# Decoder layer on one core: stacked self scores, softmax two slots ahead, projections a row ahead, another beginning

## The chip, the cores and the metric

The kernel runs on one core of a Trainium2 chip. The metric is the device time of one execution in microseconds (us). Before the change the median of three runs is 853.41 us (852.83 to 853.52).

## What is computed

One decoder layer over 8 batch rows ("rows" below) of 128 tokens and width 512, in float32. Three residual steps follow one another:

```python
x = x + self_attention(layernorm(x))               # 32 query heads, 8 key/value heads, head width 16, rotary, causal
x = x + cross_attention(layernorm(x), ctx_4096)    # 32 query heads, 8 key/value heads, head width 128, rotary, masked
x = x + router_mix(layernorm(x))                   # 64 experts, best 8 by softmax, weighted sum of bias rows
```

In the self attention of one row: q = n @ Wq (128 x 512), k = n @ Wk and v = n @ Wv (128 x 128 each), rotary on q and k, scores = q k^T / 4 per head, causal mask, softmax, times v, and the 128 x 512 result @ Wo. In the cross attention the keys and values are ctx @ Wk and ctx @ Wv, 128 x 1024 each per row.

## The kernel before

Every engine runs its own list of instructions in order, and the lists are joined by semaphores. Products that need more precision than one fast pass (fp32r) are made of three: each operand is split into a high part (a cast to fp32r, on ScalarE) and a low part (the difference, on VectorE or GpSimd), and `product3` (L1188) adds high x low, high x high and low x high in a PSUM bank.

The kernel has a beginning (weights of the first stage come in and are split, L283 to L316), the self stage, the cross stage (8 groups of 8 slots, from L1391 on TensorE) and a short last stage with the router. The change touches the beginning and the self stage.

The self stage runs over 8 rows r, each with 8 slots u (64 slots n = 8r + u); a slot is the softmax of four heads. On TensorE a slot (L1270) is: transposes of the four probability tiles (`transpose_probs`, L1196), a share of the row's projections, in odd slots the product of eight heads' probabilities with v (L1315, 16 small matmuls), then `scores` for slot u + 2 (L1260). The projections in row r are: keys and values of the context (`make_kx` L1233, `make_vx` L1244: 12 matmuls of 128x512 for each half), the next row's q and k, v (`make_q`, `make_kv`), and the transposes in between. After slot 7 the output product of the row (L1330, four 128x512 products in plain float32) goes to bank 7, and VectorE adds it to X (`add_attention`, L893).

A score product contracts over all 128 partitions of qT, which hold eight groups of 16. So that only one group counts, the keys are spread: `kTz_h` (GpSimd, L407) and `kTz_l` (VectorE, L883) hold, for each of the eight groups, kT with the rows of the other groups set to zero, by a multiplication with `rows`. Scores of a slot are one `product3`, three fp32r matmuls of 128x512. The spreading for row r + 1 is done in slot 6 of row r, and the scores of slot 0 of row r + 1, at the end of slot 6, wait for it (`wait_for_row`, L1266).

The softmax of slot n: VectorE masks and takes the maximum (`mask_scores`, L804, four instructions with a read of the accumulator each), ScalarE takes the exponentials with their sums (L535), VectorE the reciprocals (L819), GpSimd multiplies (`normalise`, L389). In slot u these engines work on slot n + 1. ScalarE also copies out of PSUM: `take_probsT`, `take_qT`, `take_xnT`, `take_kxT`, `take_vx`, `take_attention`.

SyncE issues the transfers: in the beginning the weights one after another, all eight rows of X among them before the cross weights (L289); places in the on-chip memory that are reused make it wait (L292). In a row it loads the next context and stores the context's keys and values (L318). GpSimd issues eight indirect loads of rotary rows in the beginning (L384).

Of the kernel before, what the change touches and what calls it, by code (L numbers as in the profile page):

```python
# [14 lines left out]
P = 128  # L15
NB = 8
# [22 lines left out]
def decoder(nc, x, ctx, pos, mask, wq_s, wk_s, wv_s, wo_s, wq_x, wk_x, wv_x, wo_x,  # L39
            router_w, router_b, expert_b, c_ident, c_causal, c_rope_self, c_rope_cross, c_rows, out):  # L40
    k_dram = nc.dram_tensor("k_cross", (NG, XD, NB * P), F32, kind="Internal").ap()
    v_dram = nc.dram_tensor("v_cross", (NB, P, NG * XD), F32, kind="Internal").ap()

    with ExitStack() as whole:
# [51 lines left out]
        rows = one("rows", [P, NG])  # L96
# [18 lines left out]
        kT_h, kT_l = one("kT_h", [P, P], F32R), one("kT_l", [P, P])  # L115
        kTz_h, kTz_l = one("kTz_h", [P, NG, P], F32R), one("kTz_l", [P, NG, P], F32R)
# [63 lines left out]
        wo1_in, context_in, gathered, kv_in = sem("wo1_in"), sem("context_in"), sem("gathered"), sem("kv_in")  # L180
# [16 lines left out]
        kTz_hs, kTz_ls = sem("kTz_hs"), sem("kTz_ls")  # L197
# [34 lines left out]
        TURN_ROW = {2: 0, 3: 1, 4: 2, 5: 3, 6: 4, 7: 5}  # L232
        TURN_BANK = [7, 7, 7, 7, 7, 6, 5, 6]
        TABLE_ROWS = {2: (0, 2), 3: (2, 4), 4: (4, 6), 6: (6, 8)}
# [13 lines left out]
        def as_read(t):  # L248
# [15 lines left out]
                  wo1[:, 0:2, :], wo1[:, 2:4, :]]  # L264
# [8 lines left out]
        def loaded(k):  # L273

            return places[k % len(places)].rearrange("p i n -> p (i n)").rearrange("p (c n) -> p c n",
                                                                                   c=weights1[k][3])
# [5 lines left out]
        def _(sp):  # L282
# [13 lines left out]
            wait_for_split(sp, len(places))  # L296

            for g in range(NG):
                sp.dma_start(wo1[SD * g:SD * (g + 1), :, :],
# [3 lines left out]
            wait_for_split(sp, len(places) + 2)  # L303
# [14 lines left out]
            def row_stores(r, last):  # L318
                if not last:

                    sp.wait_ge(cxT_ps, ONE + r + 1)
                    sp.dma_start(cx[:], ctx[r + 1]).then_inc(context_in, 16)

# [6 lines left out]
            for r in range(NB - 1):  # L330
                row_stores(r, False)
            row_stores(NB - 1, True)
# [42 lines left out]
        def _(pool):  # L375
            for started in (qr_ready, kxr_ready, kTz_hs, prob_ready, q_ready, ring_l):
# [3 lines left out]
            pool.dma_start(rows[:], c_rows).then_inc(small_in, 16)  # L380
            pool.dma_start(causal[:], c_causal).then_inc(small_in, 16)
            nc.gpsimd.memset(vz[:], 0.0).then_inc(vz_zero, 1)
            pool.wait_ge(pos_ready, 1)
            for b in range(NB):  # L384
                pool.indirect_dma_start(out=rope_x[:, b, :], out_offset=None, in_=c_rope_cross,
                                        in_offset=bass.IndirectOffsetOnAxis(ap=posu[:, b:b + 1], axis=0))\
                    .then_inc(gathered, 16)
# [19 lines left out]
            def spread_keys_high(r):  # L407

                pool.wait_ge(kT_hs, ONE + r + 1)
                pool.wait_ge(s_ready, ONE + r * NU)  # L410
                nc.gpsimd.tensor_tensor(kTz_h[:], as_read(kT_h[:]).unsqueeze(1).to_broadcast([P, NG, P]),
                                        rows[:].unsqueeze(2).to_broadcast([P, NG, P]), ALU.mult).then_inc(kTz_hs, 1)

# [5 lines left out]
            def self_slot(r, u, last):  # L419
# [1172 lines left out]
```

## Time and profile before

| | us |
|---|---|
| median of three runs | 853.41 |
| the profiled execution's own time | 853.82 |
| its span, first to last instruction | 851.9 |
| beginning, up to the transposes of row 0, slot 0 | 35.5 |
| row 0, from there to the same point of row 1 | 40.0 |
| rows 1 to 6, each | 36.4 |
| row 7, up to the first product of the cross stage | 38.1 |
| cross stage and router | 520.2 |

The profile shows one execution. Busy time of an engine is the time in which it executed an instruction; a matmul's record is longer than its share of the engine, because the next starts before it ends, so costs on TensorE are read from the distance of starts, which the chain of waits shows as the length of a piece. A piece of that chain is what released the next one, or the instruction before it on the same engine. A row is taken here from its slot-0 transposes (L1199) to those of the next.

### The profile page before, as it was taken

The numbers are of one execution on the slowest core, as the hardware profiler recorded it, in microseconds if no ns is written. First come the engines' busy times: TensorE is split into PE (matmuls) and PEld (weight loads), VectorE is DVE, ScalarE is ACT, GpSimd is POOL, SyncE is SP. The second block draws the span as 40 slices with busy tenths as digits, with TensorE's granted clock in tenths as the row PEclk, the third lists the DMA queues.
The fourth block names the chain that finished last, engine by engine and source line by source line (L and its number), as shares of the span: only waits on it lengthen the run. The fifth ranks groups of instructions, "written<-read, shape, count | busy, mean of one in ns | idle before, by whom it ended". The sixth has DMA issues, their size and how long they took to land.

```text
span 851.9 us, 14722 instructions
## 1 busy us (share of the span) xinstructions
PE 793.5 (93%) x4440; PEld 633.5 (74%) x4440; DVE 573.5 (67%) x2002; ACT 433.4 (51%) x1451; POOL 393.7 (46%) x438
## 2 busy tenths in 40 slices
PE   4599999999999988799999999999999999999987
PEld 3476676867667665688888888888888888888773
DVE  5856565656546555767667777776776676777787
ACT  3665656666565595344444444444444444444642
POOL 5644443444444353655445555455554454554210
PEclk9599999999999999999999999999999999999999
DMA  9722102010110105030211211211211212100002
GB/s 306 186 59 63 50 15 63 1 63 26 38 63 1 50 1 172 28 110 26 88 38 38 87 38 29 85 38 38 87 38 34 79 38 87 37 13 11 5 1 99
DMA packets 49373, 49.63 MB, mean 58 GB/s; under 512 B 2672, under 2 KB 37632, under 8 KB 49296
## 3 DMA queue, kind: packets, MB, share of 16 engines
q1 hardware_dynamic: 48784, 47.56, 18.2%
q0 software_dynamic: 512, 1.14, 0.4%
q8 instruction: 37, 0.61, 0.3%
q14 instruction: 40, 0.33, 0.1%
HBM read 38.20 MB, written 10.49 MB: 57 GB/s over the span
## 4 chain that ended last, share of the span: by engine, by line
PE 82%; DVE 8%; ACT 3%; issue 3%; POOL 2%; DMA 1%; SPq 1%; DVEq 0%; ACTq 0%
PE bank L1191 12%; PE bank L1193 12%; PE bank L1192 11%; PE bank L1477 7%; PE bank L1473 7%; PE bank L1474 7%; PE bank L1413 6%; PE bank L1199 6%; PE bank L1330 3%; PE bank L1315 2%; DVE kTz_l L886 2%; PE bank L1179 2%; PE bank L1506 2%; PE bank L1504 2%; PE bank L1503 2%
## 5 line engine op out<-in xcount | busy, mean ns | idle before, releaser
L394 POOL TENSOR_TENSOR probs<-exps,rsums 128x256 f32<-128x256 f32 x256 | 162.1, 645 | 182.6 <-DVE rsums L819 178.4
L535 ACT ACTIVATE exps<-neg_scores,neg_max 128x128 f32<-128x128 f32 x512 | 199.2, 393 | 17.3 <-DVE neg_max L811 16.4
L732 ACT CAST pT_h<-bank 128x512 fp32r<-128x512 f32 x64 | 37.4, 585 | 137.1 <-PE bank L1199 137.1
L1191 PE MATMUL bank<-xn2T_l,wq_h 128*128 128x512 f32 x256 | 105.1, 411 | 1.5 <-DVE X L895 0.8
L1473 PE MATMUL bank<-wo_l,oT_h 128*128 128x512 f32 x256 | 100.4, 392 | 0.3 <-issue 0.3
L1193 PE MATMUL bank<-xn2T_h,wq_l 128*128 128x512 f32 x256 | 100.1, 391 | 0.0
L1192 PE MATMUL bank<-xn2T_h,wq_h 128*128 128x512 f32 x256 | 99.9, 390 | 0.0
L1474 PE MATMUL bank<-wo_h,oT_h 128*128 128x512 f32 x256 | 99.7, 389 | 0.0
L535 ACT ACTIVATION_READ_ACCUMULATOR exps<-neg_scores,neg_max 128x1 f32 x512 | 97.3, 190 | 0.0
L819 DVE RECIPROCAL rsums<-sums 128x2 f32<-128x2 f32 x256 | 35.5, 160 | 91.3 <-ACT exps L535 89.1
L736 ACT CAST oT_h<-bank 128x512 fp32r<-128x512 f32 x64 | 37.7, 589 | 114.3 <-PE bank L1506 114.3
L468 POOL TENSOR_TENSOR Q<-ra,rb 128x512 f32<-128x512 f32 x64 | 84.1, 1313 | 17.9 <-DVE rb L1006 17.8
L1199 PEld LDWEIGHTS bank<-ident,probs 128*128 128x128 f32 x512 | 61.9, 141 | 38.6 <-issue 26.6
L1199 PE MATMUL bank<-ident,probs 128*128 128x128 f32 x512 | 77.9, 275 | 12.2 <-POOL probs L394 11.4
L455 POOL TENSOR_TENSOR wq_l<-ring,wq_h 128x512 fp32r<-128x512 f32 x32 | 41.2, 1288 | 94.2 <-ACT wq_h L664 94.2
L455 POOL TENSOR_TENSOR wo_l<-ring,wo_h 128x512 fp32r<-128x512 f32 x32 | 41.2, 1287 | 86.0 <-ACT wo_h L664 86.0
L544 ACT COPY probsT<-bank 128x512 f32<-128x512 f32 x64 | 37.6, 587 | 81.0 <-PE bank L1199 81.0
L1004 DVE TENSOR_TENSOR ra<-bank,table 128x512 f32<-128x512 f32 x64 | 44.3, 692 | 44.1 <-PE bank L1193 44.0
L811 DVE CUSTOM_DVE_ANT_0 neg_scores<-bank,causal 128x128 f32<-128x128 f32 x256 | 58.8, 286 | 20.1 <-PE bank L1193 20.1
L834 DVE TENSOR_TENSOR oT_l<-bank,oT_h 128x512 fp32r<-128x512 f32 x64 | 44.3, 692 | 41.5 <-ACT oT_h L736 41.3
L1413 PE MATMUL bank<-k_g,Q 128*128 128x128 f32 x512 | 67.8, 275 | 1.5 <-POOL Q L468 1.5
L1477 PE MATMUL bank<-wo_h,oT_l 128*128 128x512 f32 x256 | 68.8, 391 | 0.0
(174 smaller groups left out, 1753.3 us busy)
## 6 DMA issues: line engine op xcount, KB each, us to landing
ring<-in_L_xattn_Wq SPq DMA_DIRECT2D x32, 256.0 KB, 2.8
ring<-in_L_xattn_Wo SPq DMA_DIRECT2D x32, 256.0 KB, 2.6
k_cross<-kxT SPq DMA_DIRECT2D x8, 512.0 KB, 3.2
v_cross<-vx SPq DMA_DIRECT2D x8, 512.0 KB, 2.6
k_g<-k_cross SPq DMA_DIRECT2D x8, 512.0 KB, 4.1
v_in<-v_cross SPq DMA_DIRECT2D x8, 512.0 KB, 5.6
X<-in_x SPq DMA_DIRECT2D x8, 256.0 KB, 8.4
cx<-in_ctx SPq DMA_DIRECT2D x8, 256.0 KB, 2.8
```

The lines of the kernel that those rows point to most:

```text
L394: nc.gpsimd.tensor_tensor(probs[:, i, h], exps[:, i, h], rsums[:, i, h].unsqueeze(2).to_broadcast([P, UH // 2, P]), ALU.mult)\
L455: nc.gpsimd.tensor_tensor(to, piece, as_read(high), ALU.subtract).then_inc(ring_l, 1)
L468: nc.gpsimd.tensor_tensor(Q[:, head, half * HALF_TOK:(half + 1) * HALF_TOK], ra[:, i], rb[:, i], ALU.add).then_inc(q_ready, 1)
L535: last = nc.scalar.activation(exps[:, i, h, :], neg_scores[:, i, h, :], ACT.Exp, bias=neg_max[:, i, h:h + 1], scale=-1.0, accum_out=sums[: ...
L1191: nc.tensor.matmul(ps, a_h, b_l, start=(first and t == 0), stop=False)
L1192: nc.tensor.matmul(ps, a_h, b_h, start=False, stop=False)
L1193: last = nc.tensor.matmul(ps, a_l, b_h, start=False, stop=(final and t == len(terms) - 1))
L1199: last = nc.tensor.transpose(ps[:, h * P:(h + 1) * P], probs[:, i, h, :], ident[:])
L1413: last = nc.tensor.matmul(bank[2 + b % 2][:, h * P:(h + 1) * P], Q[:, h, b * P:(b + 1) * P], k_g[:, i, b * P:(b + 1) * P], start=True, sto ...
L1473: nc.tensor.matmul(bank[7][:], oT_h[:, h, :], wo_l[:, i, h, :], start=(h == 0), stop=False)
L1474: nc.tensor.matmul(bank[7][:], oT_h[:, h, :], wo_h[:, i, h, :], start=False, stop=False)
L1477: last = nc.tensor.matmul(bank[7][:], oT_l[:, h, :], wo_h[:, i, h, :], start=False, stop=(h == GH - 1))
```

## The change

- Scores. `q_stack` (for each chunk c of two groups: 32 partitions of q high, 32 of q low, 32 of q high again) and `k_stack` (k high, k high, k low at the same partitions, each of two groups in columns of its own, zeros elsewhere) turn the three passes into one: a slot's scores are two matmuls of 128x256. The stacks are built by DMA through DRAM: per row four stores of the split parts (`split_out`), six loads into `k_stack` (two buffers) and two times three into `q_stack`. `kTz_h`, `kTz_l`, `rows` and their two multiplications are gone; two memsets of the stacks come in the beginning.
- Softmax. In slot u VectorE, ScalarE and GpSimd work on slot n + 2, not n + 1; the scores of slot n + 2 are issued first in the slot, and the product with v for the slots before comes in the next even slot.
- Projections. q and x transposes for row r + 2 are made in row r, k and v of r + 1 in slot 0, `make_kx` and `make_vx` are cut into halves over slots, `make_vx(.., 0)` uses bank 7. The output product of row r (now in bank 4) is in slot 1 of row r + 1.
- Beginning. X rows 3 to 7 are loaded after the weights, into which places the last key and value weights go first; the context of row 0 comes later, gathers 1 to 7 move into row 0; q, k and v of row 1 and the first `make_kx` are made before slot 0; some matmuls on `ident` (`keep_busy`) fill waits.
- Row 7 has an order of its own (`last_row_slot`), with the transposes of the cross stage's input in slots 5 to 7 and behind.

The diff, cut to its core:

```diff
+        q_stack = one("q_stack", [P, NG // 2, GH, P], F32R)
+        k_stack = one("k_stack", [P, 2, NG // 2, 2 * P], F32R)
+        Q_PARTS, K_PARTS, PART = (0, 1, 0), (0, 0, 1), 2 * SD
 # SyncE, beginning
-            sp.dma_start(cx[:], ctx[0]).then_inc(context_in, 16)
                 if k == SELF_W:
-                    for b in range(1, NB):
+                    sp.dma_start(cx[:], ctx[0]).then_inc(context_in, 16)
+                    for b in (1, 2):
                         sp.dma_start(X[:, b, :], x[b]).then_inc(x_in[b], 16)
-                if k >= len(places):
-                    wait_for_split(sp, k - len(places) + 1)
+                if k >= 9:
+                    wait_for_split(sp, k - 8)
...
+            def split_out(r):
+                for part, (high_or_low, ready) in enumerate(((kT_h, kT_hs), (kT_l, kT_ls))):
+                    sp.wait_ge(ready, ONE + r + 1)
+                    sp.dma_start(k_split[part], as_read(high_or_low[:])).then_inc(k_out, 16)
+                for part, (high_or_low, ready) in enumerate(((qT_h, qT_hs), (qT_l, qT_ls))):
+                    sp.wait_ge(ready, ONE + r + 1)
+                    sp.dma_start(q_split[part], as_read(high_or_low[:]).rearrange("p j t -> p (j t)")).then_inc(q_out, 16)
+            def stack_keys(r):
+                sp.wait_ge(k_out, 32 * (r + 1))
+                sp.wait_ge(s_ready, ONE + max(r - 1, 0) * NU)
+                for part, of in enumerate(K_PARTS):
+                    for e in range(2):
+                        a = part * PART + e * SD
+                        sp.dma_start(as_read(k_stack[a:a + SD, r % 2, :, e * P:(e + 1) * P]),
+                                     k_split[of].rearrange("(c e d) t -> e d c t", e=2, d=SD)[e])\
+                            .then_inc(k_stack_in, 16)
+            def stack_queries(r, i):
+                sp.wait_ge(q_out, 32 * (r + 1))
+                if r:
+                    sp.wait_ge(s_ready, ONE + (r - 1) * NU + 4 * i + 4)
+                for part, of in enumerate(Q_PARTS):
+                    sp.dma_start(as_read(q_stack[part * PART:(part + 1) * PART, :, 2 * i:2 * i + 2, :]), ...)
...
+            wait_for_split(sp, 10)
+            for b in range(3, NB):
+                sp.dma_start(X[:, b, :], x[b]).then_inc(x_in[b], 16)
 # SyncE, in a row
+                    split_out(r + 1)
+                    stack_keys(r + 1)
+                    stack_queries(r + 1, 0)
+                    stack_queries(r + 1, 1)
 # GpSimd, in a slot
-                if u == 6 and not last:
-                    spread_keys_high(r + 1)
-                if not last or u + 1 < NU:
-                    normalise((u + 1) % 2, n + 1, n)
-                if u < 2:
-                    cross_key_sum(r, u)
+                for i, at in enumerate((1, 3) if r == NB - 1 else (3, 4)):
+                    if u == at:
+                        cross_key_sum(r, i)
+                if n + 2 < SLOTS:
+                    normalise(u % 2, n + 2, n + 1)
 # VectorE, row 0
+                    if r == 0 and u < 3:
+                        split_low1(range(8 + u, 9 + u))
+                    if r == 0 and u in (1, 2, 3, 4, 5):
+                        first_statistics(range(u + 2, u + 3))
 # TensorE
-                product3(bank[u % 2][:], [(qT_h[:, j, :], qT_l[:, j, :], kTz_h[:, g, :], kTz_l[:, g, :])])\
-                    .then_inc(s_ready, 1)
+                for b in range(2):
+                    c = 2 * half + b
+                    last = nc.tensor.matmul(bank[u % 2][:, b * 2 * P:(b + 1) * 2 * P], q_stack[:, c, j, :],
+                                            k_stack[:, r % 2, c, :], start=True, stop=True)
+                last.then_inc(s_ready, 1)
...
+            def self_slot(r, u):
+                softmax_to_values(r, u)        # scores of n + 2, transposes of n, in even slots the product with v
+                if u == 0 and r:
+                    make_kv(r + 1)
+                    make_kx(r, 0, range(0, 2))
+                if u == 1 and r:
+                    self_output(r - 1)
+                if u == 2:
+                    turn_k(r + 1)
+                    turn_q(r + 1)
+                    if r:
+                        make_kx(r, 0, range(2, EC))
+                if u == 3:
+                    make_kx(r, 1)
+                if u == 4:
+                    turn_kx(r, 0)
+                    make_vx(r, 0)
+                if u == 5:
+                    turn_kx(r, 1)
+                    make_vx(r, 1, range(0, 2))
+                if u == 6:
+                    make_vx(r, 1, range(2, EC))
+                    if r + 2 < NB:
+                        turn_x(r + 2)
+                    turn_context(r + 1)
+                if u == 7 and r + 2 < NB:
+                    make_q(r + 2)
```

## Rows read from the trace of the kernel before

**Rows 1.** Page, parts 1 and 2: busy time by engine; GB/s in 40 slices

```profile
PE 793.5 (93%) x4440; PEld 633.5 (74%) x4440; DVE 573.5 (67%) x2002; ACT 433.4 (51%) x1451; POOL 393.7 (46%) x438
...
GB/s 306 186 59 63 50 15 63 1 63 26 38 63 1 50 1 172 28 110 26 88 38 38 87 38 29 85 38 38 87 38 34 79 38 87 37 13 11 5 1 99
```

**Rows 2.** Stretches: length, busy PE, PEld, DVE, ACT, POOL, then clock, DMA share, GB/s

```profile
35.47:75.46 39.99, 36.74 (x223) 26.81 (x224) 22.94 (x102) 23.99 (x86) 18.57 (x21) 0.95 0.44 90
148.17:184.55 36.38, 34.40 (x223) 25.29 (x222) 21.16 (x105) 22.11 (x84) 15.51 (x20) 1.00 0.11 37
293.64:331.69 38.05, 32.24 (x222) 23.56 (x220) 21.39 (x91) 30.12 (x91) 17.40 (x20) 1.00 0.09 29
331.69:851.90 520.21, 504.65 (x2628) 421.47 (x2628) 377.40 (x1136) 230.26 (x740) 242.40 (x254) 1.00 0.17 53
```

**Rows 3.** Chain of waits in row 3: start us, length us, what

```profile
148.17 0.44 PE bank L1199 x4
148.84 0.23 PE bank L1192
...
161.72 0.12 PE bank L1192
...
163.47 0.57 PE bank L1315 x16
164.04 0.43 PE bank L1191
```

**Rows 4.** Chain of waits at the end of row 3

```profile
173.83 2.15 DVE kTz_l L886
...
176.80 1.20 POOL probs L394 x2
...
178.79 0.59 ACT probsT L544
...
180.98 3.56 PE bank L1330 x8
```

**Rows 5.** Groups of instructions in row 3 (ScalarE, VectorE, GpSimd): busy us, mean ns, idle

```profile
L535 ACT ACTIVATE exps<-neg_scores,neg_max 128x128 f32<-128x128 f32 x32 | 12.4, 393 | 0.3 <-DVE neg_max L811 0.2
L811 DVE CUSTOM_DVE_ANT_0 neg_scores<-bank,causal 128x128 f32<-128x128 f32 x33 | 7.6, 286 | 2.8 <-PE bank L1193 2.8
L826 DVE TENSOR_TENSOR kxa<-bank,rope_x 128x512 f32<-128x512 f32 x2 | 1.4, 692 | 0.7 <-PE bank L1193 0.7
L394 POOL TENSOR_TENSOR probs<-exps,rsums 128x256 f32<-128x256 f32 x16 | 9.7, 613 | 17.4 <-DVE rsums L819 16.9
L417 POOL TENSOR_TENSOR kxr<-kxa,kxb 128x512 f32<-128x512 f32 x2 | 2.6, 1292 | 2.1 <-DVE kxb L829 2.1
```

**Rows 6.** Page, part 6, DMA issues: KB each, median us from issue to landing

```profile
k_cross<-kxT SPq DMA_DIRECT2D x8, 512.0 KB, 3.2
...
cx<-in_ctx SPq DMA_DIRECT2D x8, 256.0 KB, 2.8
```

**Rows 7.** DMA view and timeline of SyncE: small loads, and issue times

```profile
wo<-in_L_attn_Wo SPq DMA_DIRECT2D x8, 128.0 KB, 4.8
...
33.95 3.61 SPq L299 DMA_DIRECT2D wo<-in_L_attn_Wo  x8
...
63.40 0.37 SPq L325 DMA_DIRECT2D k_cross<-kxT  x1
```

**Rows 8.** Chain of waits in the beginning

```profile
9.94 12.21 DMA kxr<-in_L_xattn_Wk
```

**Rows 9.** Timeline of the beginning: statistics and a weight split on VectorE

```profile
13.86 1.87 DVE L938 BATCH_NORM_STATS2 stats<-X 128x6 f32<-128x512 f32 x3
...
38.84 1.21 DVE L834 TENSOR_TENSOR wv_l<-ring,wv_h 128x1024 fp32r<-128x1024 f32 x1
```

**Rows 10.** Stretches of the beginning: as rows 2, with the granted clock

```profile
28.00:35.50 7.50, 2.92 (x7) 1.87 (x7) 6.86 (x21) 4.27 (x11) 6.20 (x5) 0.50 0.28 90
...
41.00:44.00 3.00, 3.00 (x17) 2.47 (x16) 3.00 (x6) 0.59 (x1) 0.00 (x0) 1.00 1.17 172
```

More of the change, by code:

```diff
@@ L95, in decoder @@
         rope_s = one("rope_s", [P, 2 * SD])
-        rows = one("rows", [P, NG])
         posi = one("posi", [P, NB], I32)
@@ L674, in take_xn2T, with take_table @@
                                bank[TURN_BANK[b]][:].rearrange("p (c t) -> p c t", c=EC)).then_inc(xn2T_hs, 1)
-            for u in range(1, NU):
-                self_slot(NB - 1, u, True)
-                if u == 1:
+            def take_table(a, z):
+                act.wait_ge(tab_ps, z // 2)
+                nc.scalar.copy(table[:, :, a * P:z * P], bank[6][:].rearrange("p (i t) -> p i t", i=2))\
+                    .then_inc(tab_ready, 1)
+            for u in range(NU):
+                self_slot(NB - 1, u)
+                if u == 3:
                     load_table(ACT.Sqrt)
@@ new lines, in values @@
+            def values(n):
+                r, j = n // NU, (n % NU) // 2
+                pe.wait_ge(pT_ready, ONE + n + 2)
+                if j == 0:
+                    pe.wait_ge(v_ready, ONE + r + 1)
+                    pe.wait_ge(x1_ready, ONE + r)
+                for half in range(2):
+                    for i in range(UH):
+                        at = half * GH * VW + i * VW
+                        done = nc.tensor.matmul(bank[4][i * VW:(i + 1) * VW, j * P:(j + 1) * P], vz[:, at:at + VW],
+                                                probsT[:, half, i, :], start=(half == 0), stop=(half == 1))
+                    done.then_inc(av_done, 1)
@@ L1271, in self_slot, with self_output, softmax_to_values @@
+            def self_output(r):
+                pe.wait_ge(wo1_in, 16 * NG)
+                pe.wait_ge(at_ready, ONE + r + 1)
+                for j in range(GH):
+                    done = nc.tensor.matmul(bank[4][:], atT[:, j, :], wo1[:, j, :], start=(j == 0), stop=(j == GH - 1))
+                done.then_inc(o_ps, 1)
+            def softmax_to_values(r, u):
                 n = r * NU + u
-                pe.wait_ge(pT_ready, ONE + r * NU + max(u - 1, 0))
+                if n + 2 < SLOTS:
+                    pe.wait_ge(masked, ONE + 2 * n + 2)
+                    scores((n + 2) // NU, (n + 2) % NU)
+                pe.wait_ge(pT_ready, ONE + max(n - 1, 0))
@@ L1300, in self_slot @@
                 if u == 6:
[L1301 to L1302 removed]
+                    make_vx(r, 1, range(2, EC))
+                    if r + 2 < NB:
+                        turn_x(r + 2)
                     turn_context(r + 1)
[L1304 to L1318 removed]
@@ L1319, in self_slot @@
-                if not last or u + 2 < NU:
-                    pe.wait_ge(masked, ONE + 2 * n + 2)
-                    if u == 6:
-                        wait_for_row(r + 1)
-                    scores((u + 2) % NU)
-                if u == 7:
-                    pe.wait_ge(wo1_in, 16 * NG)
-                    pe.wait_ge(at_ready, ONE + r + 1)
-                    if last:
-                        pe.wait_ge(xn2T_ls, 5)
-                    for j in range(GH):
-                        done = nc.tensor.matmul(bank[7][:], atT[:, j, :], wo1[:, j, :], start=(j == 0),
-                                                stop=(j == GH - 1))
-                    done.then_inc(o_ps, 1)
@@ L1334, in _, with keep_busy @@
-            pe.wait_ge(ident_in, 16)
-            turn_context(0)
-            turn_x(0, 0)
+                if u == 7 and r + 2 < NB:
+                    make_q(r + 2)
+            def keep_busy(n):
+                for _ in range(n):
+                    nc.tensor.matmul(bank[3][:, 0:P], ident[:], ident[:], start=True, stop=True)
+            pe.wait_ge(ident_in, 16)
+            keep_busy(7)
+            turn_x(0)
+            keep_busy(10)
+            wait_for_split(pe, 1)
+            make_q(0, range(0, 2))
```

505 lines of the change are left out of this document (265 added, 240 removed).

## The prediction, made before the changed kernel ran

> **What bounds the kernel now.** I read the busy shares first: TensorE is busy 93% of the span, no other engine over 67% [rows 1]. Then the stretches [rows 2], because a share over 852 us mixes stages. The cross stage (520.2 us) is not touched, so its time stays unless it starts in another state. The change works on the first 331.7 us: a beginning of 35.5, row 0 of 40.0, six rows of 36.4 that repeat to 0.03 us, and row 7 of 38.1. In a middle row TensorE is busy 34.40 of 36.38 us, VectorE 21.2, ScalarE 22.1, GpSimd 15.5 [rows 2]: TensorE bounds the row, and it is idle 1.98 us. The chain of waits then says what a piece of TensorE work costs (distance of starts, not length of records): 0.23 us for an fp32r matmul of 512 columns, 0.12 for one of 256, 0.44 for four transposes, 0.57 for the 16 products with v, and 0.43 rather than 0.23 for an fp32r matmul right behind those [rows 3]. At the end of the row it shows where the idle time is: TensorE waits for the spreading of the keys on VectorE (2.15 us), then for the normalising and the copy that this pushed back, before the output product of 3.56 us [rows 4].
>
> **The change part by part.**
>
> *Scores.* Three matmuls of 512 become two of 256: 3 x 0.23 = 0.69 becomes 2 x 0.12 = 0.24, 0.45 us less for each slot [rows 3]. The extra 0.20 behind a block of plain-float32 work stays, it only falls on another matmul. The products with k and v, the same 256 columns, run at 0.12 with a new weight load for each, so the weight load doesn't hide the gain. Eight slots: 3.6 us per row, all on TensorE, which bounds the row.
>
> *Spreading.* Both multiplications go. The stall of 1.98 us per row goes with them, if the stacks arrive in time. VectorE falls to about 19, GpSimd to about 13.6 us per row, ScalarE stays at 22.1. A middle row then has 36.38 - 3.6 - 1.98 = 30.8 us of TensorE work and nothing else near it.
>
> *The transfers in place of it.* They start with q low, the last thing split, on VectorE at the end of slot 3: in that slot it does the masks (four of 0.29 that overlap a little, 0.9 us), the context rotation (0.69 and two of half that size, 1.4), the reciprocals, then q low [rows 5]. From there in SyncE's order: the store of q low (issue 0.37 [rows 7], landing between 2.8 and 3.2 for bigger ones [rows 6], taken 2.6 for 256 KB without waiting), and in its shadow the six key loads, each 0.37 to 0.45 of issue (3.61 for eight small loads [rows 7]), 2.2 to 2.7 in all, although the key parts were stored long ago. Then three query loads, 1.2 us of issue, and the landing of the last, taken 2.6 (bounds: 1.9, under any 256 KB load, to 4.8, which small loads in a burst took [rows 7]). Sum 0.4 + 2.6 + 1.2 + 2.6 - 0.3 = 6.5 us (5.4 to 9.5). The first score of the next row opens slot 6. TensorE's work from the end of slot 3 to there is slot 4 (0.24 + 0.44 + 0.57 + 0.44 + 12 x 0.23 = 4.5) and slot 5 (0.24 + 0.44 + 0.44 + 6 x 0.23 = 2.5), 7.0 us, and q low can end up to 1.3 us into slot 4, as VectorE runs behind. So the cover is about used up: I take 0.3 us of wait per row, bounds 0 and 3. The second half of the queries has eight slots. On SyncE the store of the context keys, of the values and the next context load stand behind these 16 issues; each has slots to spare.
>
> The Trainium skill (DMA: Bandwidth & Descriptors, Anatomy of one DMA) gives a fixed cost of about 2.0 us for a transfer, most of it the receipt of the write, heaviest into HBM. No row before shows one of these small transfers alone. With 2.0 for both landings, an estimate from that page, the sum would be 1.2 us shorter and the wait of 0.3 us gone, 2 us over the kernel; the sum goes by the rows.
>
> *Softmax two slots ahead.* Chain of one slot: masks 0.9, exponentials 4 x 0.39 = 1.6, reciprocals, normalising 1.2 [rows 4, 5], about 4.2 us, against two slots of 3.8 on average. It is covered in the middle rows. What is left are short waits where slots are uneven: the product with v in slot 2 waits until VectorE has read the output product out of bank 4 (0.7 us behind 0.7 of other work); the turned keys of slot 4 wait for GpSimd, which sums them (1.3 [rows 5]) behind a rotation late in slot 3; the q product in slot 7 waits for ScalarE, which in slots 5 and 6 has 0.6 + 1.6 + 1.2 = 3.4 us against 2.5 and 3.5 of TensorE. Each is 0 to 0.4 us; I take 0.2 together. Middle row: 30.8 + 0.3 + 0.2 = **31.3 us** (30.3 to 34), six of them 187.8 against 218.2: 30.4 less.
>
> *Beginning.* Loads in front of the last key weights fall by five rows of X (1.25 MB), which were in the 12.21 us from issue to landing of one of them [rows 8]. q and k of row 0 come about 3 us sooner. But their stacks go through the same queue, behind the value weights that are now in it, some 6.7 MB in all, near 24 us at the 306 GB/s of the first slice [rows 1]: stores land near 25, issues and loads bring the stacks at 30.5, and the first masks start at 31.0, where before they started at 30.55. The last key split stands behind the masks on VectorE and ends near 34; the first context product (2.8 us, before it stood behind slot 0) and then slot 0: transposes at 37.6 against 35.5. Two memsets on GpSimd lie beside the loads.
>
> *Row 0.* TensorE's part falls to 30.8 - 1.4 - 2.8 - 3.6 = 23 us, since k and v of row 1, a context half and an output product are elsewhere. VectorE gets it instead: 19 less 1.7, plus three splits of 1.2 to 1.6, plus five statistics of 0.8 [rows 9], plus one wait that is new: in slot 1 it wants X row 3, and SyncE issues that load only when VectorE's split just ahead is done, so it stands for a whole landing, 2.8 to 3.3 us [rows 6], with masks, k low and rotations of the next slots behind it. That makes 29 us of VectorE, 34 with the chain through ScalarE and GpSimd at both ends. Row 1's transposes: 37.6 + 34.4 = 72.0 (66 to 78) against 75.5: **3.5 us less**.
>
> *Row 7.* 38.05, plus the output product of row 6 (3.56), minus six scores of 0.45: 38.9. Its end is a chain over ScalarE (30.1 busy before [rows 2], a block of exponentials a slot), with two more turned rows and a table behind the last slot: plus 1. **40.0 us, 2.0 more** (38.5 to 42).
>
> *Sum.* 853.82 of the profiled execution (span 851.9 and 1.9 around it) - 30.4 - 3.5 + 2.0 = 821.9; the median of the runs is 0.4 lower, so **821.5 us**. Own range 814 to 829.
>
> **The rivals.**
>
> *Late stacks.* Two round trips through DRAM by 16 issues from one queue take 2 us more than the cover in every row. For it: the sum has no reserve, and burst loads took 4.8 [rows 7]. Against it: the queue is idle (DMA share 0.11 [rows 2]). Seven rows x 2 = 14: 835 us.
>
> *Late stacks, slower.* The same mechanism in the scores that open slot 6 turns the result over when it costs 32 / 7 = 4.6 us a row, a round trip of some 11 us and not 6.5. At 5 us a row: 856. A load that lands after 7 and a store after 5 would do it; no row of the idle queue comes near.
>
> *Bad start.* TensorE waits for VectorE in row 0 and falls to the lower clock. The granted clock was 0.50 (1.2 GHz) from 28 to 35.5 us, where TensorE had been busy 2.92 of 7.5 us, and 1.00 (2.4 GHz) after it had worked without a gap [rows 10]. Row 0's projections (some 40 matmuls of 512) at the lower level cost 0.2 more each, 8 us, half of it hidden behind VectorE; with the stall of X row 3 drawn out, T(row 1) comes at 80: 829.5.
> The Trainium skill (TensorE: Matmul & The Clock Gate, HAM oscillation) has a matmul loop that waits for transfers fall back to the low clock each time; the trace agrees for 28 to 35.5 us, and in row 0 it would be this rival.
>
> *Everything covered.* No new waits, rows of 30.3, row 1 at 68: 821.5 - 6 - 4 = 811.
>
> *The scores don't get cheaper.* If a 256-column pair costs as much as three passes (the weight load bound them), only the stall goes: 6 x 3.6 + 3 = 24 less gain, 846. The 0.12 of rows 3 speak against it.
>
> **How the numbers follow.** Forecast 0.60, everything covered 0.13, late stacks 0.12, bad start 0.11, scores not cheaper 0.02, slower by late stacks 0.02. The range 809 to 835 leaves out the last two and the tails. A measurement of this kernel can tell about 0.2% from no change; faster by more 0.97, within 0.01, slower 0.02.
>
> **What the changed profile would show.** Right: slot-0 transposes 31.3 us apart in rows 1 to 6; TensorE busy near 30.5 of it; scores at 0.12 us apart; hardly a wait of the first score in slot 6; VectorE idle about 3 us in row 0 before the statistics of X row 3; row 1 at 72; the cross stage again 520 us. Wrong: waits for `k_stack` or `q_stack` of over 1 us a row, a clock under 1.00 after 45 us, ScalarE without gaps in slots 5 to 7, or a row over 33 us.

## The result, and the profile after

| | before | after | prediction |
|---|---|---|---|
| median of the runs, us | 853.46 (4 runs, 852.83 to 854.24) | 840.64 (4 runs, 836.40 to 843.78) | 821.5 (809 to 835) |
| ratio | 1 | 0.984 [0.981, 0.988] | 0.963 |
| profiled execution, us (span) | 853.8 (851.9) | 841.66 (839.7) | 821.9 (820.0) |

The change makes the kernel faster, by 12.8 us and not by 32. The direction is right and the time lies above the range. The four runs of the changed kernel lie up to 7.4 us apart; all stretches below are of the one profiled execution, which took 841.66.

The stretches are those of [rows 2], between the slot-0 transposes of two rows. The windows of the kernel after, in order: row 0, row 1, row 2 (rows 3 and 4 are like it, 31.3 and 31.4), row 5, row 6, row 7 up to the first cross product, and the cross stage. Columns are length, busy time and count of TensorE, its weight loads, VectorE, ScalarE and GpSimd, then the granted clock, the DMA share and GB/s.

```profile
39.95:82.22 42.27, 28.20 (x167) 22.06 (x166) 25.25 (x109) 23.73 (x80) 20.88 (x23) 0.80 0.51 140
82.22:118.35 36.13, 31.58 (x215) 24.57 (x214) 19.46 (x105) 23.85 (x94) 15.54 (x22) 0.95 0.28 87
118.35:149.71 31.36, 30.02 (x215) 23.38 (x214) 18.44 (x102) 21.77 (x84) 13.66 (x20) 1.00 0.32 95
212.43:246.66 34.23, 31.46 (x216) 24.36 (x214) 18.45 (x102) 21.78 (x84) 13.63 (x20) 0.95 0.29 88
246.66:274.61 27.95, 26.68 (x199) 20.64 (x198) 16.08 (x90) 19.07 (x74) 12.48 (x18) 1.00 0.35 108
274.61:317.85 43.24, 36.01 (x238) 26.31 (x237) 23.61 (x98) 31.54 (x96) 16.04 (x20) 0.92 0.11 37
317.85:839.70 521.85, 506.87 (x2628) 422.92 (x2628) 377.28 (x1136) 230.31 (x740) 242.21 (x254) 0.99 0.17 53
```

| us | before | forecast | after | after less forecast |
|---|---|---|---|---|
| start of row 0 | 35.5 | 37.6 | 39.95 | +2.4 |
| row 0 | 39.8 | 34.4 | 42.3 | +7.9 |
| row 1 | 36.4 | 31.3 | 36.1 | +4.8 |
| rows 2, 3, 4, each | 36.4 | 31.3 | 31.4 | +0.1 |
| row 5 | 36.4 | 31.3 | 34.2 | +2.9 |
| rows 6 and 7 | 74.6 | 71.3 | 71.2 | -0.1 |
| cross stage | 520.2 | 520.2 | 521.85 | +1.65 |
| span | 851.9 | 820.0 | 839.7 | +19.7 |

So the middle row came out as worked out, to 0.1 us. The miss lies elsewhere: the start with row 0 (10.2), row 1 (4.8), row 5 (2.9), the cross stage (1.65).

**Row 0.** In the timeline of TensorE (start, duration, operation, in brackets the idle time before it and what ended it) three waits stand in this row:

```profile
44.80 0.63 PE L1279 MATMUL bank<-ident,probs 128*128 128x128 f32 x4 [3.23 <-POOL probs L450]
52.77 0.80 PE L1271 MATMUL bank<-wk_l,cxT_h 128*128 128x512 f32 x1 [3.10 <-DVE kT_l L901]
71.32 0.77 PE L1362 MATMUL bank<-k_stack,q_stack 128*128 128x256 f32 x2 [5.74 <-DMA q_stack<-q_split]
```

The longest is the first score of row 1. The chain of waits that leads to it (start, length, what):

```profile
47.99 2.61 DMA X<-in_x
...
55.18 0.38 SPq L357
...
57.92 1.17 SPq L305
...
59.14 4.72 DMA k_split<-kT_l
67.53 3.65 DMA q_stack<-q_split
...
71.32 0.77 PE bank L1362 x2
```

VectorE waits 2.61 us for X row 3 and therefore ends the value split (`wv_l`) late. SyncE has waited for that split, and only then issues the four ring loads (L357, 1 MB: the first weights of the cross stage, into a ring of four places), the context load, and behind them the parts of k. The store of k low is in flight beside the ring loads and lands after 4.72 us, and the stack loads take 3.65. Behind the wait the clock is low, and the work of the late row runs slower as well. A window of the kernel after:

```profile
70.00:75.00 5.00, 3.68 (x25) 2.78 (x26) 0.93 (x8) 1.35 (x6) 0.00 (x0) 0.54 0.71 184
```

**Row 1.** The chain and the timeline of VectorE show a wait for the last of the seven table gathers, which GpSimd now issues one a slot. Twenty us later one of the six key loads takes 1.36 us to issue where the others take 0.43, and the first score of slot 6 waits 0.99 us:

```profile
84.88 3.54 DMA rope_x<-in_c_rope_cross,posu
...
104.96 1.36 SPq L317
```
```profile
88.54 0.29 DVE L878 CUSTOM_DVE_ANT_0 neg_scores<-bank,causal 128x128 f32<-128x128 f32 x1 [4.42 <-DMA rope_x<-in_c_rope_cross,posu]
```

**Row 5.** The chain shows an issue of SyncE of 1.43 us where the others of its kind take 0.43, the wait that comes of it (1.90 us in the timeline of TensorE), and matmuls 0.43 us apart behind it where 0.23 is their distance at the full clock [rows 3]:

```profile
231.83 1.43 SPq L327
...
233.78 3.00 DMA q_stack<-q_split
...
236.91 0.48 PE bank L1362 x2
...
240.08 0.43 PE bank L1273
```

**The middle row.** All waits of TensorE in row 3, where [rows 4] had one long chain of them:

```profile
158.71 0.65 PE L1376 MATMUL bank<-probsT,vz 128*32 128x128 f32 x16 [0.20 <-DVE X L956]
166.39 0.66 PE L1259 MATMUL bank<-ident,kxr 128*128 128x128 f32 x4 [0.28 <-POOL kxr L466]
172.80 0.48 PE L1362 MATMUL bank<-k_stack,q_stack 128*128 128x256 f32 x2 [0.51 <-DMA q_stack<-q_split]
177.81 0.47 PE L1271 MATMUL bank<-wq_l,xnT_h 128*128 128x512 f32 x1 [0.38 <-DVE xnT_l L901]
```

### The profile page after: what moved, and what is told of

It reads as the page before. It is cut to its first block, busy times and chain, and to the rows that moved or that the text cites. A ratio compares the mean times of both kernels' runs of the same rounds, so it can differ in the third digit from the quotient of the medians.

```text
span 839.7 us, 14856 instructions
## 1 busy us (share of the span) xinstructions
PE 778.9 (93%) x4440; PEld 635.9 (76%) x4440; DVE 553.6 (66%) x1995; ACT 433.9 (52%) x1456; POOL 379.5 (45%) x431
## 4 chain that ended last, share of the span: by engine, by line
PE 71%; DVE 9%; ACT 6%; DMA 6%; SPq 4%; issue 3%; POOL 0%; ACTq 0%; DVEq 0%
PE bank L1271 9%; PE bank L1273 9%; PE bank L1272 9%; PE bank L1598 7%; PE bank L1602 7%; PE bank L1599 7%; PE bank L1538 7%; PE bank L1279 4%; ACT exps L582 3%; PE bank L1385 3%; DMA q_stack<-q_split 3%; SPq L317 3%; PE bank L1631 2%; PE bank L1629 2%; PE bank L1628 2%
## 5 line engine op out<-in xcount | busy, mean ns | idle before, releaser
L803 ACT CAST oT_h<-bank 128x512 fp32r<-128x512 f32 x64 | 37.6, 587 | 114.8 <-PE bank L1631 114.8
L878 DVE CUSTOM_DVE_ANT_0 neg_scores<-bank,causal 128x128 f32<-128x128 f32 x256 | 58.8, 286 | 42.3 <-PE bank L1362 37.3
L886 DVE RECIPROCAL rsums<-sums 128x2 f32<-128x2 f32 x256 | 36.1, 160 | 70.2 <-ACT exps L582 67.7
L502 POOL TENSOR_TENSOR wo_l<-ring,wo_h 128x512 fp32r<-128x512 f32 x32 | 41.2, 1287 | 86.1 <-ACT wo_h L724 86.1
L591 ACT COPY probsT<-bank 128x512 f32<-128x512 f32 x64 | 37.4, 585 | 68.9 <-PE bank L1376 42.4
```

Source lines behind the costliest of these rows:

```text
L502: nc.gpsimd.tensor_tensor(to, piece, as_read(high), ALU.subtract).then_inc(ring_l, 1)
```

## The experiments

The theory: the middle row is as predicted, and each miss is an order that can be changed by itself, namely the place of the ring loads (row 0), the place of the wait for the gathers (row 1), and the keys that stand between q low and its stack (the thin cover, row 5 above all). The rivals: the round trips through DRAM are slow whatever the order; a wait that is taken away only moves; what the middle row gained isn't owed to the scores. Edits are to the changed kernel unless something else is said. The first four runs had one profiled execution each beside a kernel before of 855.4 us, so they are read by the stretches of their traces, as is e8; e5 to e7 have four runs each. The stretches of the table go by the starts of records and lie up to 0.2 us beside those of the windows. A difference of the whole span between two of the kernels with a single profiled execution says little by itself, as the changed kernel's own runs lie up to 7.4 us apart; a stretch in which a named wait goes says more.

| us | start | row 0 | row 1 | row 2 | row 3 | row 4 | row 5 | row 6 | row 7 | cross stage | span |
|---|---|---|---|---|---|---|---|---|---|---|---|
| after | 39.8 | 42.3 | 36.1 | 31.4 | 31.3 | 31.4 | 34.2 | 28.0 | 43.4 | 521.9 | 839.7 |
| e1, wait for the gathers later | 39.3 | 39.7 | 32.3 | 31.4 | 31.4 | 31.4 | 33.5 | 27.9 | 43.7 | 520.1 | 830.7 |
| e2, ring loads later | 39.3 | 35.2 | 39.5 | 31.3 | 31.6 | 31.7 | 34.2 | 27.9 | 43.9 | 520.1 | 834.7 |
| e3, keys before q | 42.1 | 43.2 | 36.3 | 30.6 | 30.6 | 31.4 | 31.0 | 27.1 | 42.4 | 520.7 | 835.6 |
| e4, scores three times | 39.4 | 41.9 | 35.2 | 33.4 | 33.4 | 33.4 | 33.4 | 30.0 | 42.3 | 521.3 | 843.5 |
| e5, the edits of e1, e2, e3 | 41.2 | 35.0 | 31.0 | 30.6 | 30.8 | 30.7 | 30.6 | 27.1 | 42.8 | 523.0 | 823.0 |
| e6, and statistics later | 42.2 | 35.8 | 30.9 | 30.6 | 30.6 | 31.7 | 30.6 | 27.1 | 43.2 | 521.3 | 824.1 |
| e7, and filler matmuls | 40.9 | 35.5 | 30.7 | 30.7 | 30.6 | 30.6 | 30.6 | 27.3 | 42.9 | 523.0 | 822.9 |
| e8, before with two score matmuls | 33.6 | 40.2 | 37.0 | 35.8 | 36.6 | 37.0 | 35.8 | 36.6 | 38.5 | 521.4 | 852.5 |

**e1: the wait for the gathers later.** VectorE waits for the tables where it first needs the last of them, not three slots before.

```diff
                     if r == 0 and u == 7:
                         invert_spread(2, 3, NB)
+                    if r == 1 and u == 2:
                         dve.wait_ge(gathered, 16 * (NB - 1))
```

> VectorE's wait for the seven gathered rotary rows is moved from the end of slot 7 of row 0 to the end of slot 2 of row 1, before the first use. Theory: in the changed kernel this wait holds VectorE for 4.4 us at 84 us, and that is why row 1 takes 36.1 us and not 31.4. Then row 1 (slot-0 transposes of row 1 to those of row 2) falls to 31.4 to 32.5 us and the kernel by 4 to 5 us, to about 836. Rival: row 1 is long because ScalarE loads its function tables in slot 6 of row 0 and the low clock of 70 to 78 us has put everything behind; then the 4.4 us turn up as another wait and row 1 stays above 34.5.

Measured: row 1 takes 32.3 instead of 36.1 us, and the window of the row shows the full clock:

```profile
79.00:111.30 32.30, 30.00 (x216) 23.42 (x215) 19.07 (x105) 23.94 (x94) 15.38 (x22) 1.00 0.32 97
```

The wait was the cause of 3.8 us of row 1. It did not move: what is left over a middle row, 0.9 us, is a longer wait for the query stack (1.42 us against 0.51), as here too the six key loads in front took 3.59 us to issue and not 2.74. Row 0 is 2.6 us shorter here though nothing in it is changed: with the ring loads in their old place it was 39.7 to 43.2 us in four kernels, so only differences above that spread say something of row 0.

**e2: the ring loads later.** SyncE waits for the value split and issues the four ring loads behind row 1's stacks.

```diff
-            wait_for_split(sp, VALUE_W)
-            for u in range(RING):
-                cross_weights(0, u)
             for r in range(NB):
                 row_transfers(r)
+                if r == 0:
+                    wait_for_split(sp, VALUE_W)
+                    for u in range(RING):
+                        cross_weights(0, u)
```

> SyncE's wait for the last value weights and the four loads of cross weights (1 MB) are moved behind the transfers of row 1's stacks; they are needed only in row 7. Theory: in row 0 the stores of k and q for row 1 stand behind these loads in the transfer queue (k low lands 4.7 us after its issue, 1.9 in other rows), so the first scores of row 1 wait 5.7 us, and TensorE goes to the lower clock behind that wait. Then k low lands within 2.5 us, the wait falls to 0 to 2 us, and the slot-0 transposes of row 1 come at 75 to 78 us, not 82.2: 4 to 7 us off the kernel. Rival: VectorE, late by the wait for X row 3, sets the time of q low and so the stacks; then the wait falls by less than 2 us and row 1 starts after 80.

Measured: row 0 takes 35.2 us, 4.5 under the lowest of the four with the old place. The timeline of SyncE and that of TensorE: k low now goes out at 52.46 instead of 59.1, and the first score of row 1 waits 0.51 instead of 5.74 us.

```profile
52.46 0.33 SPq L305 DMA_DIRECT2D k_split<-kT_l  x1
...
59.22 2.72 SPq L317 DMA_DIRECT2D k_stack<-k_split  x6
```
```profile
65.80 0.47 PE L1362 MATMUL bank<-k_stack,q_stack 128*128 128x256 f32 x2 [0.51 <-DMA q_stack<-q_split]
```

So the round trip isn't slow by itself; what stood in front of it was. The run moves two things at once, SyncE's wait with its issues and the 1 MB beside the stores, and doesn't say which share each has. Part of the gain goes back in row 1, 39.5 instead of 36.1. The last gather is issued as much earlier as the row is (77.31 us against 84.88), but the four ring loads now go out just ahead of it, and it lands after 5.86 us and not after 3.54; VectorE waits 6.74 us for it. From the timeline of SyncE and the chain:

```profile
77.22 2.57 SPq L356 DMA_DIRECT2D ring<-in_L_xattn_Wq  x4
...
77.31 5.86 DMA rope_x<-in_c_rope_cross,posu
```

**e3: the keys before q.** The six key loads are issued as soon as both parts of k are stored, in front of the stores of q.

```diff
                     sp.dma_start(k_split[part], as_read(high_or_low[:])).then_inc(k_out, 16)
+                stack_keys(r)
                 for part, (high_or_low, ready) in enumerate(((qT_h, qT_hs), (qT_l, qT_ls))):
...
             split_out(0)
-            stack_keys(0)
...
                     split_out(r + 1)
-                    stack_keys(r + 1)
```

> In every row the six loads into the key stack are issued right behind the two key stores, before SyncE waits for q high and q low. Theory: in the middle rows the path from q low to the last query load goes through the issue of the six key loads (2.7 us), which takes 0.7 us more than the landing of q low that they were meant to be hidden by; then the wait of the scores for the query stack in slot 6 (0.65 us in most rows, 1.9 in one) goes, rows 2 to 4 fall from 31.36 to 30.6 to 30.9 us, and row 0 by about 1 us: 4 to 6 us off the kernel. Rival: with the wait gone the next one takes its place (the x parts in slot 7 wait for ScalarE), and rows stay at 31.2 or more.

Measured: rows 2 and 3 take 30.6 us, 0.7 less, and no wait for the stacks is left in them. Row 5 takes 31.0 instead of 34.2. There SyncE has a slow issue again (3.83 us for six), but the wait is 0.16 us. The timelines of SyncE and TensorE in row 5:

```profile
232.71 3.83 SPq L328 DMA_DIRECT2D q_stack<-q_split  x6
```
```profile
237.28 0.48 PE L1361 MATMUL bank<-k_stack,q_stack 128*128 128x256 f32 x2 [0.16 <-DMA q_stack<-q_split]
```

So the thin cover of the stacks was the cause of row 5, and the six key issues were 2.7 us of the path. Row 4 takes 31.4 us: there the slow issue (3.84 us for six) falls among the key loads, in front of the stores of q, and 0.61 us of wait comes back. The forecast 1 us off row 0 didn't come, and rows 0 and 1 stay about as long as they were, as these have other causes. The order has a price in the beginning, where the stores of q now stand behind key loads that wait for k to land: TensorE waits 6.32 us for the first query stack, not 3.66, and row 0 starts at 42.1 instead of 39.8.

**e4: the scores three times.** Each of the two score matmuls is issued three times, so that TensorE has about the work of the three old ones (0.71 us a slot in the chain below, 3 x 0.23 before) in the new order.

```diff
-                for b in range(2):
+                for b in (0, 1, 0, 1, 0, 1):
```

> The changed kernel with each slot's two score matmuls issued three times (six of 128x256, the same result written three times): TensorE's score work is again that of before, 0.7 us a slot, with stacks and all other parts of the change. Theory of the prediction: TensorE bounds the middle rows, so each row gets longer by 8 x 0.47 = 3.7 us less the wait for the query stack (0.65 us) that this covers: 34.4 (34.0 to 35.1) in place of 31.36, and six rows 18 us, kernel 855 to 862. Rival: the rows are bounded by the chain over SyncE and the softmax engines, and TensorE has room: rows stay under 33 us.

Measured: rows of 33.35 us, in which TensorE never waits. A window of row 3, 0.05 us shorter than the row, and the scores in the chain:

```profile
149.90:183.20 33.30, 33.30 (x247) 27.18 (x246) 18.64 (x102) 21.80 (x84) 13.72 (x19) 1.00 0.30 90
```
```profile
154.05 0.71 PE bank L1362 x6
```

That is less than the 34.4 expected, and the rival (under 33) isn't borne out either. This parts the gain of a row, 5.0 us: 36.4 to 33.35 (3.0) is the new order with the full score work, 33.35 to 31.4 (2.0) the cheaper scores. The 3.0 are the 2.0 us of idle time, which are gone, and 1.0 us less of TensorE's work (34.40 to 33.35). "The new order" is the spreading that is gone, the second softmax slot and the moved projections together; no run parts them. The work of the scores falls by 33.35 - 30.02 = 3.3 us, of which 1.3 turn into idle time, since TensorE now catches up with the others.

**e8: the kernel before with two score matmuls.** The edit is to the kernel before: only the product of the high parts is left, as two matmuls of 256 columns; the products with the low parts are left out. So its scores cost what the changed kernel's cost, with the spreading and the one-slot softmax as before.

```diff
-                product3(bank[u % 2][:], [(qT_h[:, j, :], qT_l[:, j, :], kTz_h[:, g, :], kTz_l[:, g, :])])\
-                    .then_inc(s_ready, 1)
+                for b in range(2):
+                    keys = kTz_h[:, g, :][:, 2 * b:2 * b + 2, :]
+                    last = nc.tensor.matmul(bank[u % 2][:, b * 2 * P:(b + 1) * 2 * P], qT_h[:, j, :], keys,
+                                            start=True, stop=True)
+                last.then_inc(s_ready, 1)
```

> The kernel before, with each slot's scores as two matmuls of 128x256 of the high parts alone (the products with a low part are left out; all splitting and spreading still runs). Theory: the term for the scores is 0.45 us a slot, 3.6 us a row, and the stall at the end of the row, where scores wait for the spreading (1.98 us), stays or grows a little: rows of 32.8 us (32.5 to 33.5) in place of 36.37, kernel 820 to 826 with row 0 and row 7. Rival, after e4_triple, where 3.7 us more of scores made a row only 2.0 longer: part of the saved work turns into waits here too, and rows stay at 33.8 or more.

Measured: 854.32 us beside 853.32 of the kernel before (852.66 to 856.5): no gain. TensorE is busy 31.4 us of 35.8 in a row at the full clock, so 3.0 us of work are saved and the row gets 0.6 shorter; other rows take up to 37.0 at 0.95. The windows of two rows, and three of the waits of TensorE in the second of them (it has 4.1 us of them in all):

```profile
110.80:146.60 35.80, 31.40 (x215) 23.47 (x214) 21.23 (x102) 22.21 (x84) 15.44 (x20) 1.00 0.12 37
183.20:220.20 37.00, 32.88 (x215) 24.23 (x213) 21.40 (x103) 22.22 (x84) 15.43 (x20) 0.95 0.12 37
```
```profile
200.14 0.63 PE L1199 MATMUL bank<-ident,probs 128*128 128x128 f32 x4 [1.01 <-POOL probs L394]
207.80 0.63 PE L1199 MATMUL bank<-ident,probs 128*128 128x128 f32 x4 [0.62 <-POOL probs L394]
...
211.56 0.47 PE L1265 MATMUL bank<-kTz_h,qT_h 128*128 128x256 f32 x2 [1.04 <-DVE kTz_l L886]
```

The place of the wait at 207.80 in the kernel before:

```profile
173.03 0.63 PE L1199 MATMUL bank<-ident,probs 128*128 128x128 f32 x4 [0.17 <-POOL probs L394]
```

The first two waits are for normalised probabilities, before the spreading of this row begins at 207.6 us; the third is for the spreading itself. So most of the saved work turns into waits, and the lower clock takes the rest. Cheap scores in the old order gain nothing; e4 and e8 together say that the order comes first. That the second softmax slot is the part of the order that does it fits the waits for the probabilities, but it is argued: e8 keeps the spreading too, and no run has one without the other.

**e5: all three edits.**

> The three edits of the first runs together in the changed kernel: gathered rows waited for in row 1, cross weights behind row 1's stacks, key loads issued before the wait for q. Theory: they are three separate delays (row 1: 3.9 us; row 0: 7.1; each middle row 0.8, and the low clock behind one long wait of row 4, 2.9), so the gains add: row 0 34.5 to 35.5 us, row 1 31 to 32, rows 2 to 5 30.6 to 31.0, kernel 820 to 825. Rival: with the cross weights moved, their loads meet the gathers and the stores of row 0 and row 1 keeps a wait of 2 us or more; kernel 826 to 830.

Measured: 825.02 us (823.76 to 826.35), ratio to the kernel before 0.966 [0.962, 0.969]; 15.6 us under the changed kernel. The gains of the rows add: row 0 is 35.0, row 1 31.0, rows 2 to 5 30.6 to 30.8, and so does the price of e3: row 0 starts at 41.2. The windows of rows 0 and 1:

```profile
41.20:76.20 35.00, 25.45 (x168) 20.00 (x167) 25.25 (x109) 23.57 (x79) 20.92 (x24) 0.85 0.55 143
76.20:107.20 31.00, 29.94 (x215) 23.32 (x214) 18.98 (x105) 23.88 (x94) 15.31 (x22) 1.00 0.44 135
```

**e6: the statistics a slot later.** The wait for X row 3 stands in slot 1 of row 0; here, on top of e5, the statistics come a slot later.

```diff
-                    if r == 0 and u in (1, 2, 3, 4, 5):
-                        first_statistics(range(u + 2, u + 3))
+                    if r == 0 and u in (2, 3, 4, 5):
+                        first_statistics(range(u + 1, u + 2))
+                    if r == 0 and u == 5:
+                        first_statistics(range(7, 8))
```

> As e5_three, and VectorE takes the statistics of X rows 3 to 7 one slot later each (rows 6 and 7 both in slot 5). Theory: VectorE then no longer stands for the landing of X row 3 (2.7 us at 48 us, with the masks of slot 4 and k low behind it, for which the context product of slot 3 waits 3.1 us), and row 0 gets 2 to 3 us shorter than in e5_three. Rival: row 0 is VectorE's sum of work or the chain of its softmax, and the wait only moves: less than 1 us.

Measured: 826.26 us (824.96 to 826.79), no gain over e5. VectorE no longer waits for X row 3, and the wait of TensorE for k low (3.11 us in e5) is gone. But there are shorter waits further on, the longest for the query stack of row 1 (0.69 us in e5), and row 0 takes 35.8 us. That wait in the timeline of TensorE, and a piece of the chain that leads to it:

```profile
68.38 0.48 PE L1364 MATMUL bank<-k_stack,q_stack 128*128 128x256 f32 x2 [2.54 <-DMA q_stack<-q_split]
```
```profile
53.72 5.40 DMA k_split<-kT_l
```

Here the rival is right that the wait only moves, though not by VectorE's chain: k low goes out 0.5 us earlier than in e5, but behind the five loads of X (1.25 MB, issued from 50.46 us on), and its store takes 5.40 us to land. So the wait has moved into the transfers.

**e7: filler matmuls in the beginning.** On top of e6, matmuls that nobody reads fill the waits before the first scores and before the first context product, to keep the clock up.

```diff
             make_kv(1)
+            keep_busy(14)
             for u in range(2):
                 scores(0, u)
+            keep_busy(11)
             wait_for_split(pe, KEY_W)
```

> As e6_four, and idle matmuls on the identity fill TensorE's two waits before slot 0 (3.7 us for the stacks, 2.6 us for the last key split). Theory: these waits put TensorE on the lower clock, where the first context product's 12 matmuls take 0.43 us each and not 0.23, and row 0 starts cold; then slot 0's transposes come 2.4 us sooner and row 0's matmuls up to 55 us run at 0.23, 1 to 2 us more: 3 to 4 us off in all. Rival: the clock falls all the same between 41 and 53 us, where TensorE waits for VectorE and GpSimd, and row 0 is bounded by these; 2.4 us at most, or nothing if slot 0 waits for the softmax.

Measured: 825.22 us (822.57 to 825.77), not to be told from e5 or e6. Row 0 starts at 40.9 instead of 42.2, as the first context product runs at the full clock. Its 12 matmuls take 2.9 us and not 5.3, so the clock gives 2.4 us; 1.2 of them are lost, as the first scores come 0.6 us later than in e6 and the second filler ends 0.6 us after the key split. The first filler was too small (14 last 3.29 us and leave a wait of 3.46 behind them), and from 45 to 55 us the clock is low again, with other waits there:

```profile
45.00:50.00 5.00, 3.44 (x29) 2.61 (x30) 4.71 (x25) 3.87 (x16) 4.47 (x5) 0.68 0.14 16
```

What is left in the beginning is 1.3 us, less than the spread of the runs.

## Where the prediction was right and where it failed

*Middle row: right in sum, and partly by luck, as two terms were off against each other.* Forecast 30.8 of TensorE's work + 0.3 + 0.2 of waits = 31.3, measured 31.36. The work is 30.02: the new order took out 1.0 us that weren't reckoned, while the scores took out 3.3 and not 3.6 (e4). The waits are 0.20 + 0.28 + 0.51 + 0.38 = 1.4. The wait for the stacks was put at 0.3 (bounds 0 and 3) and is 0.5 in a common row; the path from q low behaved as worked out. Its rows in the chain of row 2:

```profile
134.51 0.32 SPq L308
...
137.75 0.37 SPq L327
...
138.63 2.67 DMA q_stack<-q_split
```

From the issue of the store to the landing of the last load (141.30) are 6.8 us, where 6.5 were forecast.

The Trainium skill (DMA: Bandwidth & Descriptors, Anatomy of one DMA) has about 2.0 us of fixed cost, for transfers that GpSimd issues; these are issued by SyncE. For the parts' stores and the key loads the profile after agrees (next fence, KB and us to landing), for the query loads not; the store's landing was hidden behind the six key issues, so the estimate of the prediction by that page, no wait at all, did not come true.

```profile
q_stack<-q_split SPq DMA_DIRECT2D x48, 128.0 KB, 2.8
```
```profile
q_split<-qT_l SPq DMA_DIRECT2D x8, 256.0 KB, 2.0
k_stack<-k_split SPq DMA_DIRECT2D x48, 32.0 KB, 1.9
```

*How the gain of the row was put together: in part otherwise.* The sum booked 3.6 us for the scores and 2.0 for the stall, less 0.5 of new waits. e4 shows 3.0 us without cheaper scores, the 2.0 of the stall and 1.0 of work that the sum didn't have, and 2.0 for the scores behind it: 3.3 of work, of which 1.3 turn into idle time. e8 shows no gain for cheaper scores in the old order. The prediction called the second slot a cover ("4.2 us against two slots of 3.8") and took savings of TensorE as the row's own; e8 shows that they were not, as long as the order stayed.

*Row 0: the step that failed most, 7.9 us.* The wait of VectorE for X row 3 was nearly right (2.61 us, forecast 2.8 to 3.3). But the sum of this row goes over VectorE alone. It left out what hangs on the late value split: SyncE waits for it, in front of row 1's parts, and then 1 MB of ring loads are in flight beside them. The stacks come 5.74 us late, and the low clock (0.54) makes it longer. For the middle rows I went through SyncE's queue in order, for row 0 I did not. With the ring behind the stacks (e2, e5) row 0 is 35.2 and 35.0, against 34.4 forecast.

*Start of row 0: 2.4 us.* The first context product starts at 34.18, 0.6 us before the prediction's 37.6 less its 2.8. I priced it at 12 x 0.23 = 2.8; its matmuls are 0.43 apart, the distance at the low clock, and it takes 5.5. Behind the waits in front of it, 3.66 us for the stacks and 2.58 for the key split, the clock was low, as in [rows 10]; e7, which fills part of them, has the same product in 2.9. In the chain:

```profile
34.18 0.80 PE bank L1271
34.98 0.43 PE bank L1272
...
39.67 0.28 PE bank L1362 x2
```

The rival "bad start" had the mechanism, at the wrong place and with too small a chance: its 80 for row 1 against 82.2 measured, and there mainly from a late stack, not from VectorE alone.

*Row 1: a wait that was not costed, 4.8 us.* The change moves the seven gathers to one a slot of GpSimd and VectorE's wait for all of them to slot 7 of row 0. The prediction names neither. The last gather is issued at 84.88 and lands 3.54 us later, and VectorE stood for 4.42 us with row 1's softmax behind it. e1 gives 3.8 us of the row back; the other 0.9 are the slow issue among the key loads, as in row 5.

*Row 5: a cover that was too thin, 2.9 us.* "The cover is about used up" was right, and that one slow issue would then cost a row its wait and the clock behind it was not reckoned: 1.0 us more of issue became 1.4 us more of wait and 2.9 us of row. e3 has 2.7 us of reserve and loses 0.4 in the same row.

The Trainium skill (TensorE: Matmul & The Clock Gate, HAM oscillation) has matmuls that wait for transfers fall back to the low clock; the trace agrees here, and not in row 3, where 0.51 us of wait left the clock at 1.00.

*Rows 6 and 7: right in sum.* 71.2 us against 31.3 + 40.0. Row 6 lacks a query product and its transposes, which the middle rows have, and takes 28.0; row 7 takes 43.2, longer than forecast by as much.

*Cross stage: 1.65 us.* Not touched, but it takes 520.1 to 523.0 us in these kernels. Counted from the first cross product on, the starts of its matmuls agree to 0.1 us in all ten kernels for 466 us. The changed kernel falls behind e1, which has 520.1, by 1.2 us in the window from 490 to 500 us and by the other 0.5 in the last 12 us, where the clock is lower again (0.80 against 0.99). The first of these windows, the changed kernel and then e1:

```profile
807.85:817.85 10.00, 8.31 (x46) 6.84 (x45) 7.86 (x17) 3.45 (x7) 0.00 (x0) 0.83 0.00 0
```
```profile
800.55:810.55 10.00, 7.91 (x51) 6.38 (x50) 8.54 (x19) 3.59 (x8) 0.00 (x0) 1.00 0.00 0
```

The instructions are the same in both. Why the clock falls there in some kernels (in e5 too, 523.0) and not in others stays open; no run was made for it.

*In all.* The start and row 0 (10.2), row 1 (4.8), row 5 (2.9) and the cross stage (1.65) are the 19.7 us. With the three placements changed (e5), the span is 823.0 against 820.0 forecast: 3.6 more at the start, 0.6 in row 0, 4.0 less in rows 1 to 7, 2.8 more in the cross stage. That e5 lies so near the forecast is again partly luck.

## What to carry to other kernels

When a change moves loads, waits and a new chain into one in-order queue, walk that queue through every stretch where it is not yet in its steady state: the middle rows came out to 0.1 us, and most of the loss lay in the beginning with its first two rows, and in one row with a cover that was too thin. Work taken off the busiest engine counts only as far as the chains beside it can follow, so change the order first (3.0 us here) and save work then (2.0 us; no gain in the old order). Where the cover of a transfer is just used up, issue what doesn't need the last operand ahead of it: keys before q gave 0.7 us a row and 2.7 us of reserve. It isn't free where nothing covers it: in the beginning the same order started row 0 1.4 to 2.4 us later (e3, e5, e6). Whether keys before q from row 1 on alone would avoid that was not run.

## What was not expected of the hardware

- An issue of a small DMA on SyncE takes 0.43 us, and now and then 0.8 to 1.4 us more. In row 5 such a slow issue came in the changed kernel, in e1, in e2 and in e3, at 222 to 237 us and each time among the twelve stack loads (six of them in 3.81, 4.16, 3.85 and 3.83 us, where 2.74 is common); in row 1 of the same four kernels it came too (3.65, 3.59, 3.88 and 3.91). What makes it slow is open.
- A wait of 1.90 us of TensorE in a dense row cost a further 1.5 us by the low clock behind it (2.9 us of row for 1.4 us more of wait); one of 1.42 us (e1, row 1) left the clock at 1.00.
- Landings of the small transfers: 1.7 to 2.0 us for stores of 64 and 256 KB, 1.9 for the 32 KB key loads, 2.8 for the 128 KB query loads; 4.72 and 3.65 us when 1 MB of ring loads was in front of them.
- The same stretch of 520 us that no edit touches took 520.1 to 523.0 us. In all ten kernels the first 466 us are the same to 0.1 us; what differs comes in the rest, for the changed kernel and e1 where the granted clock differs.
